# Sharing the making of one-hot tiles between VectorE and GpSimd in a graph-network kernel

**Profiler page.** The page is one execution under the profiler, slowest core; times in us unless marked ns, Lnnn a source line. Parts: engine busy times, 40 slices in busy tenths (PEclk is TensorE's granted clock), DMA queues, the critical chain, the costliest instruction groups (busy, mean ns, idle before and its releaser), DMA issues.

```text
span 584.5 us, 15141 instructions
## 1 busy us (share of the span) xinstructions
PE 510.9 (87%) x4926; PEld 295.8 (51%) x4926; DVE 460.0 (79%) x1835; ACT 305.6 (52%) x644; POOL 311.2 (53%) x314
## 2 busy tenths in 40 slices
PE   2933565539999999999999999999999999999992
PEld 2923565425554555555555555555554555545550
DVE  7999999736877778788787787877878778787773
ACT  0100000004676766767667676676666766667665
POOL 2000000277777767676676766767667666676200
PEclk9999979759999999999999999999999999999997
DMA  4980000033555555545555555555455545555411
GB/s 106 243 246 2 1 3 1 14 58 79 137 134 143 127 137 131 127 138 119 139 129 127 138 120 138 137 120 136 119 140 133 131 130 121 135 140 124 122 63 40
DMA packets 75699, 66.19 MB, mean 113 GB/s; under 512 B 50600, under 2 KB 51624, under 8 KB 75144
## 3 DMA queue, kind: packets, MB, share of 16 engines
q1 hardware_dynamic: 59200, 43.12, 28.2%
q0 software_dynamic: 9408, 9.80, 10.9%
q10 hardware_dynamic: 7056, 12.85, 6.0%
HBM read 52.78 MB, written 12.95 MB: 112 GB/s over the span
## 4 chain that ended last, share of the span: by engine, by line
PE 77%; DVE 19%; issue 1%; DMA 1%; ACT 1%; POOL 0%; SPq 0%; POOLq 0%; DVEq 0%
PE ps_hid L901 29%; PE ps_agg L884 16%; PE ps_hid L895 16%; PE ps_y L914 15%; DVE room_b L587 10%; DVE room_a L514 2%; DVE room_b L565 1%; DVE upto L560 1%; DVE mates L550 1%; DVE mates L547 1%; DVE mates L545 1%; DVE rank_upto L575 1%; DVE mates L633 1%; DMA rows_t<-rows_tiled_dram,slot_row 0%; DVE picked L571 0%
## 5 line engine op out<-in xcount | busy, mean ns | idle before, releaser
L450 POOL DMA_INDIRECT rows_t<-rows_tiled_dram,slot_row x294 | 306.9, 1044 | 233.8 <-DVE slot_row L603 107.8
L901 PE MATMUL ps_hid<-agg,w 64*128 64x512 f32 x784 | 176.4, 589 | 0.0
L756 ACT ACTIVATE room_c<-ps_hid,b 128x1024 f32<-128x1024 f32 x98 | 109.2, 1114 | 119.9 <-PE ps_hid L901 119.9
L775 ACT ACTIVATE y_t<-res,shift,rstd 128x64 f32<-128x64 f32 x392 | 135.4, 434 | 0.9 <-DVE shift L674 0.9
L901 PEld LDWEIGHTS ps_hid<-agg,w 64*128 64x128 f32 x784 | 75.9, 187 | 92.3 <-issue 92.3
L895 PE MATMUL ps_hid<-x_T,w 64*128 64x512 f32 x392 | 97.4, 615 | 0.0
L914 PE MATMUL ps_y<-room_c,w 128*32 128x256 f32 x1568 | 95.0, 382 | 0.2 <-ACT room_c L756 0.2
L633 DVE TENSOR_SCALAR mates<-node_order,local 128x176 f32<-128x176 f32 x300 | 70.1, 308 | 1.1 <-DVE local L629 0.3
L672 DVE RECIPROCAL rstd<-std 128x8 f32<-128x8 f32 x49 | 9.9, 203 | 76.0 <-ACT std L767 73.3
L633 DVE TENSOR_SCALAR hot<-node_order,local 128x176 f32<-128x176 f32 x288 | 67.3, 309 | 0.8
L914 PEld LDWEIGHTS ps_y<-room_c,w 128*32 128x32 f32 x1568 | 45.8, 109 | 38.6 <-issue 12.8
(11 more groups left out here) (106 smaller groups left out, 334.1 us busy)
## 6 DMA issues: line engine op xcount, KB each, us to landing
x_T<-x_cols_dram SPq DMA_DIRECT2D x49, 256.0 KB, 2.7
x_t<-x_dram SPq DMA_DIRECT2D x49, 256.0 KB
out_dram<-y_t ACTq DMA_DIRECT2D x49, 256.0 KB, 2.1
rows_t<-rows_dram SPq DMA_DIRECT2D x294, 32.5 KB
room_b<-macro_flat SPq DMA_DIRECT2D x4, 1200.5 KB
rows_t<-rows_tiled_dram,slot_row POOLq DMA_INDIRECT x294
mates<-bin_flat SPq DMA_DIRECT2D x4, 392.0 KB, 6.2
w<-w_dram SPq DMA_DIRECT2D x2, 192.0 KB, 25.5
```

Of the source, the lines that this page charges most:

```text
L450: nc.gpsimd.indirect_dma_start(out=rows_t[m % 3][:, 0, t, :], out_offset=None, in_=rows_tiled[:, :], in_offset=bass.IndirectOffsetOnAxis(a ...
L756: nc.scalar.activation(hid[:, c, :], ps_hid[c][:].rearrange("p a n -> p (a n)"), ACT.Relu, bias=b_1[:, c:c + 1]).then_inc(relu_done, 1)
L775: last = nc.scalar.activation(y_t[b][:, n, :], res[b][:, n, :], ACT.Identity, bias=shift[b][:, n:n + 1], scale=rstd[b][:, n:n + 1])
L901: mm = nc.tensor.matmul(ps_hid[c][:, a, :], w_1[feats, part, c * P:(c + 1) * P], agg[feats, part, :], start=False, stop=part == 1, skip_gr ...
```

**Starting point.**

| | before |
|---|---|
| median of three runs | 587.66 us |
| the profiled execution | 586.31 us |
| its span in the profile | 584.5 us |
| TensorE matmul busy | 510.9 us (87%) |
| VectorE busy | 460.0 us (79%) |
| GpSimd busy | 311.2 us (53%) |
| VectorE in the hots by slot, in the chain | 56.89 us, from 52.08 us on |
| mean duration of one such instruction | 371 ns |
| TensorE idle there, released by the hots | 27.9 us |

**Reference program.**

```python
in_agg = segment_sum(edge_feat, dst, 50000)
out_agg = segment_sum(edge_feat, src, 50000)
upd_in = concatenate([in_agg, out_agg, x], axis=1)      # 192 features
hcat = relu(upd_in @ W1 + b1)                           # 256 units
x = layernorm(x + hcat @ W2 + b2)
```

**Modification.** Of every group of 14 tiles VectorE makes the hots of the first 11 and GpSimd those of the last 3, with the same instruction, the same inputs and into the same buffers. GpSimd waits as VectorE does for the slots, the row values and a free buffer, and TensorE waits for both halves of a group.

```diff
+BY_DVE = 11
...
+        by_slot_pooled = sem("by_slot_pooled")
...
         @block.gpsimd
...
+            pool.wait_ge(rank_chain, len(BANKS) + 1)
+            pool.wait_ge(row_chain, 2)
+            for c in range(CHUNKS):
+                if c >= SLOT_BUFFERS:
+                    pool.wait_ge(inverted, c - SLOT_BUFFERS + 1)
+                for n in range(BY_DVE, CHUNK):
+                    t = c * CHUNK + n
+                    pooled = nc.gpsimd.tensor_scalar(by_slot[c % SLOT_BUFFERS][:, n, :], slot_count[:], slot[:, t:t + 1], row_value[:, t:t + 1], ALU.is_equal, ALU.mult)
+                pooled.then_inc(by_slot_pooled, 1)
...
         @block.vector
...
-                for n in range(CHUNK):
+                for n in range(BY_DVE):
                     t = c * CHUNK + n
                     made = nc.vector.tensor_scalar(by_slot[c % SLOT_BUFFERS][:, n, :], slot_count[:], slot[:, t:t + 1], row_value[:, t:t + 1], ALU.is_equal, ALU.mult)
                 made.then_inc(by_slot_made, 1)
...
         @block.tensor
...
                 pe.wait_ge(by_slot_made, c + 1)
+                pe.wait_ge(by_slot_pooled, c + 1)
                 for n in range(CHUNK):
```

**Predicted.** VectorE was taken to bound the hots stage. With engines excluding each other, 154 x 0.29 = 44.7 us plus 42 GpSimd instructions at 0.55 us, less overlap, gave about 68 us, 11 more: 598.5 us, 8 in 10 between 575 and 614.

**Outcome.** Slower: a run takes 2.9% more time than it did.

The changed kernel takes 604.3 us (median of four runs, 604.0 to 605.8) against 587.4 us (median of four runs of the kernel before): ratio 1.0289, 95% interval 1.0264 to 1.0314, 16.9 us slower. The profiled execution took 604.15 us, its span is 602.3 us, 17.8 us longer than before.

A forecast was written before the change was run, and what follows sets the result against it.

The forecast's parts named there:

- VectorE alone bounded the stage: Making hots by slot, 52 to 109 us: VectorE's 196 instructions are the limit, 56.89 us unbroken, 290 ns each; TensorE only follows.
- GpSimd would keep up: In number alone, GpSimd's three instructions fit VectorE's 3.19 us per group if each takes under 1.06 us; estimate 0.5 to 1.0.
- a row that writes 384 columns without reading any: GpSimd's nearest profile rows, writes of the same width without input, 0.465 us; its hot was estimated from them.
- the two engines exclude each other for most of their time: In the hots stage, VectorE's instruction and a GpSimd one using SBUF mostly shut each other out; stage about 68 us.
- VectorE's compare at 0.29 ns a column: Line 565: 1.84 us for 6272 f16 columns, several columns per cycle; the hots were taken to be of the same kind.
- it comes to 598.5 us: Whole kernel's forecast time, with the hots stage about 68 us, 11 us more than before; slower by over 0.3%: chance 0.59.
- turns taken at 0.55 us: Stage sum: 154 x 0.29 = 44.7 us plus 42 GpSimd instructions at 0.55 us, less a little overlap, about 68 us.
- the other side: No exclusion: the hots stage shrinks to about 45 us, kernel 575.5 us; faster by over 0.3% had chance 0.37.
- the 12.2 us that giving 42 hots away saves: In the hots stage, 42 of 196 instructions leave VectorE at 0.29 us each, if VectorE keeps its pace.
- TensorE's matmuls behind a group: 42 matmuls after each group of hots, 2.13 us at the end, claimed to be no limit.

**Why the prediction was right in the time and wrong in the reason.**

The main cause: GpSimd needs 1.64 us alone and 1.82 us beside VectorE for one hot of 384 columns, for which VectorE's pace is 0.29 us. Its three of every 14 take 5.3 us (73.68 / 14), where VectorE made all 14 in 4.06. The stage became GpSimd's, 73.68 us in the chain in place of 56.89. With two of 14 on GpSimd instead of three the kernel took 588.65 us instead of 604.3, and with three that were a third as wide 581.86, faster than the 587.07 of before.

- That VectorE alone bounded the stage, from 52 to 109 us, and that all gain or loss there reaches the end: right. 16.8 us more in the stage and 1.0 us in the last matmuls are the 17.8 us of the span.
- That GpSimd would keep up, at 0.5 to 1.0 us an instruction: wrong, and this is the step that failed first. It was scaled from a row that writes 384 columns without reading any (0.465 us). Reading them and two operations on each make 1.64 us, 3.5 times that row. Without the multiply it is 1.33 us beside VectorE.
- That the two engines exclude each other for most of their time: wrong. In the first 18 us VectorE made 50 hots while GpSimd worked without a pause. What there is, is a price: 0.36 us of VectorE's time for each GpSimd instruction of 1.81 us, as two of five hots take 0.55 us instead of 0.37. The prediction took VectorE's compare at 0.29 ns a column as the same kind of work; the hot's pace of 0.29 us for 384 columns is 0.76 ns a column, so that row alone didn't show it. The Trainium skill, page "SBUF — State Buffer", section "Who interferes with whom", says that an instruction of VectorE that uses both ports and one of GpSimd lock each other out for a whole instruction. Whether the hot uses both ports no run shows. If it does, VectorE would have stood still for most of each 1.81 us by that rule; the trace shows five of its instructions there.
- That it comes to 598.5 us: the sum gave 68 us for the stage by turns taken at 0.55 us, and the stage took 73.7 by GpSimd's rate. The time fell into the range of 575 to 614 us because two errors worked against each other: an instruction held three times too short, and an exclusion that isn't there. Turns taken at the measured 1.64 us would have made the stage about 114 us and the kernel about 644. Luck also lay in the 0.55 us, from the low end of its own 0.5 to 1.0: at 1.0 the same sum gives about 617 us, outside the range. The direction was right for the wrong reason.
- That without exclusion the kernel would take 575.5 us: this was the other side, and it fails too. It asked that VectorE keep its pace, and VectorE did not: 42 instructions at 0.36 us cost it 15 us, more than the 12.2 us that giving 42 hots away saves. So even without GpSimd's rate VectorE pays for company. With the multiply left out of GpSimd's instruction GpSimd left the chain, and the kernel took 593.75 us in one run, 6.7 more than before. With all 196 hots made by VectorE and 28 spare ones beside them on GpSimd it took 601.55, 14.5 more than the 587.07 of before; 12.7 us of that lie in the stage.
- That TensorE's matmuls behind a group, 2.13 us, are no limit: they took 3.11 us behind the last one, at a granted clock of 0.61 instead of 1.00. The 2.13 us held for the full clock alone: in the kernel before, the group just ahead of the last took 3.61 us. The other 16.8 us of the 17.8 lie in GpSimd's piece.

Why a piece of VectorE's time goes to each GpSimd instruction was not taken apart. A short hold at a way into SBUF that both use is a likely cause, argued and not shown: there are two holds of about 0.18 us for each, and GpSimd's own instruction grows by 0.18 us in company.

The Trainium skill, page "GPSIMD Engine Reference", section "4.1 Engine selection", puts GpSimd's elementwise work with one input at roughly line rate, and with two inputs at about twice VectorE's time. This trace doesn't agree: the instruction has one input tile and two scalars and takes 1.638 us alone, against VectorE's pace of 0.29 us, 5.6 times.

**What to carry to other kernels.**

Before giving GpSimd a share of VectorE's work, have the duration of that very instruction on GpSimd: a row of the same width without an input says little of one that reads, compares and multiplies. Then count twice: GpSimd's share at its duration must fit into VectorE's remaining time, and each of its instructions takes something from VectorE besides (here 0.17 to 0.19 us at 128 columns, 0.36 to 0.45 us at 384). Here a hot given away saved 0.29 us of VectorE and cost it 0.36, so by these prices no split of this instruction at this width gains; with two of 14 given away VectorE's piece was 58.85 us instead of 56.89, and one of 14 was not run.

**What was unexpected in the hardware.**

- GpSimd's compare-and-multiply of 128 x 384 f16 takes 1.638 us alone and 1.817 us beside VectorE; 128 columns take 0.79 us in the first 14 us of the stage and 1.30 us from 70 us on, and the compare alone 1.33 us at 384, all beside VectorE.
- A shorter GpSimd instruction isn't always a cheaper neighbour: the compare alone cost VectorE 0.43 us each, the compare and multiply, which is longer, 0.36.
- VectorE's record hides this price in its median, 368 ns against 372 before; it stands in the mean (440 against 371 ns) and in the longest (636 against 379 ns). Beside each GpSimd instruction of 384 columns two of VectorE's are held up, mostly by about 0.18 us and at most by 0.35, and the others are untouched: with two of 14 on GpSimd 56 of 168, with the compare alone 84 of 154.
